# Half of a batch's output projection issued one batch later in a four-batch Mamba block

## What was changed

The `epilogue` that stands beside batch b+1 no longer always issues both halves of one batch's output. Beside batch 1 the two halves of batch 0 stand as before. Beside batch 2 only half 0 of batch 1 is left, at unit 13.6 of the batch where it stood at 9.6. Beside batch 3 stand three halves: half 1 of batch 1 at unit 5.6, then the two halves of batch 2 at units 16.6 and 28.6, where they stood at 9.6 and 18.6. The pace of the steps, the lag and the number of instructions stay the same; the PSUM bank of each shared piece and, where a bank is still held, its position follow from the new positions. The stores of the moved halves and the loads of `xt_sb` behind them move along.

```diff
         def epilogue(front, b):
-            for i in range(DC):
-                put_shared(front + (9.6, 18.6)[i], "o", i, b, 8.2, "dve", pace=1.9)
+
+            if b == 0:
+                work = ((9.6, 0, 0), (18.6, 1, 0))
+            elif b == 1:
+                work = ((13.6, 0, 1),)
+            else:
+                work = ((5.6, 1, 1), (16.6, 0, 2), (28.6, 1, 2))
+            for at_unit, i, of in work:
+                put_shared(front + at_unit, "o", i, of, 8.2, "dve", pace=1.9)
```

## The program it belongs to

```python
ada = einsum('bc,ec->be', silu(c), ada_w) + ada_b
shift, scale, gate = split(ada, 3, axis=1)
xn = layernorm(x) * (1.0 + scale[:, None, :]) + shift[:, None, :]
x_in, z = split(einsum('bsd,ed->bse', xn, in_proj_w), 2)
u = silu(causal_conv(x_in, conv_w, conv_b))              # 4 taps along time
dt_r, B, C = split(einsum('bsd,ed->bse', u, x_proj_w), [64, 80])
dt = softplus(einsum('bsr,dr->bsd', dt_r, dt_proj_w) + dt_proj_b)
# over time, for each channel d and state n
h = h * exp(dt * A) + (dt * u) * B
y = sum over n of h * C
y = (y + u * D_param) * silu(z)
out = x + gate[:, None, :] * einsum('bsd,ed->bse', y, out_proj_w)
```

## The kernel as it stood

| | before |
|---|---|
| time, median of 3 runs | 448.02 us (447.86 to 448.31) |
| the profiled execution's own time | 448.25 us |
| its span | 446.2 us |
| TensorE busy | 428.2 us (96%) |
| VectorE busy | 360.3 us (81%) |
| ScalarE busy | 295.6 us (66%) |
| GpSimd busy | 325.3 us (73%) |
| matmul steps of the output projection, L654 | 33.0 us in 64 records |
| share of the chain that ended last | PE 85%, DVE 6%, ACT 4% |

### Profiler output for the unedited kernel

How to read it: one execution, slowest core, us unless ns; L and a number is a source line. 1 busy time by engine, 2 the same in 40 slices (tenths; PEclk the granted TensorE clock), 3 DMA queues, 4 the chain that set the end, 5 groups by cost and what they waited for, 6 DMA issues and landing times.

```text
span 446.2 us, 9043 instructions
## 1 busy us (share of the span) xinstructions
PE 428.2 (96%) x3652; PEld 312.1 (70%) x3652; DVE 360.3 (81%) x385; ACT 295.6 (66%) x421; POOL 325.3 (73%) x164
## 2 busy tenths in 40 slices
PE   8997999889999999999999999999999999999995
PEld 5544676667677767667687766667778787788774
DVE  2467888987687889898688888898768898899974
ACT  3459987695697754496597755486787678477520
POOL 2014796788589956688679977668769998899970
PEclk9999899999999999999999999999999999999999
DMA  8508510000346600010317700020226710020001
GB/s 278 182 5 357 207 49 1 0 1 6 73 145 203 198 2 21 4 72 4 50 61 227 231 4 2 25 71 1 7 72 193 263 41 25 1 72 1 1 1 47
DMA packets 29112, 35.79 MB, mean 80 GB/s; under 512 B 15184, under 2 KB 17872, under 8 KB 29072
## 3 DMA queue, kind: packets, MB, share of 16 engines
q1 hardware_dynamic: 29072, 35.23, 24.9%
HBM read 30.80 MB, written 4.42 MB: 79 GB/s over the span
## 4 chain that ended last, share of the span: by engine, by line
PE 85%; DVE 6%; ACT 4%; issue 3%; POOL 1%; DVEq 0%; POOLq 0%; ACTq 0%
PE dbu_ps L699 27%; PE y_ps L712 25%; PE work_ps L622 6%; PE work_ps L654 6%; PE work_ps L618 4%; DVE h L943 4%; PE work_ps L627 4%; PE work_ps L637 3%; PE y_ps L679 2%; PE work_ps L645 1%; PE work_ps L570 1%; DVE u L906 1%; PE work_ps L649 1%; POOL prod L547 1%; PE work_ps L611 1%
## 5 line engine op out<-in xcount | busy, mean ns | idle before, releaser
L547 POOL TENSOR_TENSOR prod<-h,c_rep 128x1024 f32<-128x1024 f32 x127 | 299.9, 2376 | 77.2 <-DVE h L943 75.2
L943 DVE TENSOR_TENSOR_SCAN h<-d_a,dbu_ps 128x512 f32<-128x512 f32 x256 | 296.6, 1204 | 56.6 <-PE dbu_ps L699 54.8
L844 ACT ACTIVATE d_a<-dt,a_neg 128x512 f32<-128x512 f32 x256 | 175.5, 718 | 58.1 <-DVE h L943 57.8
L699 PEld LDWEIGHTS dbu_ps<-diag,dtu_rows 64*128 64x128 f32 x2048 | 128.6, 187 | 57.7 <-issue 37.9
L699 PE MATMUL dbu_ps<-diag,dtu_rows 64*128 64x128 f32 x2048 | 152.9, 285 | 6.3 <-DVE h L943 5.2
L712 PE MATMUL y_ps<-ident,prod 128*128 128x128 f32 x1024 | 137.6, 278 | 0.0
L712 PEld LDWEIGHTS y_ps<-ident,prod 128*128 128x128 f32 x1024 | 111.5, 141 | 22.4 <-issue 10.0
L654 PE MATMUL work_ps<-yg_cols,w_out 128*128 128x512 f32 x64 | 33.0, 602 | 2.0 <-ACT yg_cols L826 2.0
L622 PE MATMUL work_ps<-w_z,xn 128*128 128x512 f32 x60 | 31.9, 623 | 0.0
L906 DVE SCALAR_TENSOR_TENSOR u<-work_ps,vec,u 128x511 f32<-128x511 f32 (+2 forms) x36 | 26.5, 737 | 5.9 <-ACT u L794 5.6
L618 PE MATMUL work_ps<-xn,w_x 128*128 128x512 f32 x48 | 25.5, 612 | 0.0
(11 more groups left out here) (96 smaller groups left out, 259.0 us busy)
## 6 DMA issues: line engine op xcount, KB each, us to landing
c_rep<-c_dram SPq DMA_DIRECT2D x32, 512.0 KB, 4.4
diag<-diag_dram SPq DMA_DIRECT2D x48, 128.0 KB, 3.8
x_sb<-in_x_rows SPq DMA_DIRECT2D x4, 512.0 KB, 3.5
xt_sb<-in_x_cols SPq DMA_DIRECT2D x4, 512.0 KB, 3.5
diag_dram<-diag SPq DMA_DIRECT2D x16, 128.0 KB, 7.4
out_cols<-xt_sb SPq DMA_DIRECT2D x8, 256.0 KB, 2.0
diag<-in_ada_w SPq DMA_DIRECT2D x3, 512.0 KB, 6.4
w_x<-in_in_x_w SPq DMA_DIRECT2D x1, 512.0 KB, 6.8
```

The lines of the kernel that those rows point to most:

```text
L547: nc.gpsimd.tensor_tensor(prod[:, g % RP].rearrange("p n t -> p (n t)"), h[:, g % RH].rearrange("p n t -> p (n t)"), c_rep[:, j, :], ALU.m ...
L699: op = nc.tensor.matmul(bank[:, k * P:(k + 1) * P], lhsT=rows[lane, k, :], rhs=diag[lane, (b * SETS + j) % RS, k].rearrange("p t n -> p (t ...
L844: nc.scalar.activation(d_a[:, i % RA, :], dt[:, q % RT, :], ACT.Exp, scale=a_neg[:, a_col:a_col + 1]).then_inc(da_ready, 1)
L943: nc.vector.tensor_tensor_scan(h[:, g % RH, n, :], d_a[:, i % RA, :], dbu, 0.0, ALU.mult, ALU.add).then_inc(scan_done, 1)
```

## Forecast, written ahead of the run

The prediction took TensorE to bound the kernel almost everywhere. It summed 448.02 + 3.44 (last batch) - 2.4 (batch 2) = 449.06, rounded to 449.0 us, with a range of 447.3 to 450.3 us.

## Measured

| | before | after |
|---|---|---|
| median | 447.94 us (447.04 to 448.31, 6 runs) | 450.21 us (449.95 to 452.84, 6 runs) |
| the profiled execution's own time | 448.25 us | 450.14 us |
| its span | 446.2 us | 448.1 us |

The account below looks back on a forecast made before the run.

Parts of the forecast that it names:

- The gain in batch 2: Batch 2: two of four removed output steps give 1.72 us, an ended TensorE wait about 0.65 us; about 2.4 us together.
- The cost in the last batch: Last batch: TensorE is busy throughout, so four added output steps of 0.86 us cost their full length, +3.44 us.
- Two of the steps buy nothing in batch 2: Batch 2, about 289 to 300 us: VectorE is fuller, 9.87 against 8.97 us, so removing two output steps there shortens nothing.
- VectorE gains nothing there: Same stretch of batch 2: half 0's result moves later and replaces the one that leaves, so VectorE gains nothing.
- The wait that would go away: Batch 2, first output step four units later: TensorE no longer waits for the last transpose's copy, about 0.65 us gained.

## Looking back

### Why the prediction was right in direction and wrong in size

The forecast was 449.0 us, 1.06 us more than the 447.94 us of the kernel before; the measured 450.21 us is 2.27 us more, and the stages of the two traces give 2.61 us more. The measured time lies inside the stated range, 0.09 us under its upper end. The direction was right, and so was the outline, a last batch that pays in full and a batch 2 that gives back less. The gain in batch 2 was sized at 2.4 us and is 0.83 us: the prediction left out the banks that convolution taps still hold, and a tap that slipped ahead of a scan.

**The main cause.** Four output steps of 0.86 us went out of batch 2, which got only 0.83 us shorter by it, into the last batch, where their whole length counts. The last batch went from 87.71 to 91.15 us, 3.44 us, exactly 4 x 0.86, and with three of the moved steps left out it went back by 2.58 us. Batch 2 went only from 103.70 to 102.87 us. 3.44 - 0.83 = 2.61 us.

**The cost in the last batch: right.** The prediction charged the full 3.44 us because the chain there is one run of TensorE work. VectorE's full window at 400 us (10.00 of 10 us before, 8.89 after) was no sign that it hid anything: VectorE was level with TensorE, and each added TensorE step lengthened the time.

**Two of the steps buy nothing in batch 2: right.** Two of the steps of the moved half, at 290.53 and 292.58 us, stood in the stretch between ScalarE's copy of the last input projection and VectorE's next gate. That stretch takes 9.32 us in the kernel before, 9.32 us with three of the steps left out, and 9.32 us in the changed kernel once its projections are back in their old slots. The reason given, that VectorE is the fuller engine, is half of it: in the kernel before, VectorE's last scan ends at 297.85 us and ScalarE's SiLU at 297.84 us, both just ahead of the gate at 297.94 us.

**VectorE gains nothing there: right, for another reason.** The prediction let the result of half 0 (the gate and residual operation) fill the place of the one that left. It came earlier, at 283.14 us. What filled the place is a wait: after one exponential ScalarE loads a table and runs SiLU over z, and VectorE's gate waits 0.75 us for it. ScalarE's timeline of the changed kernel (start us, busy us, instruction) shows the chain from 292.37 us to the end of SiLU at about 296.3 us; the gate starts at 296.42 us. The last two lines are the same load and SiLU in the kernel before:

```profile
292.37 0.72 ACT L851 ACTIVATE d_a<-dt,a_neg 128x512 f32<-128x512 f32 x1 [1.04 <-DVE h L950]
293.11 1.28 ACT L733 ACT_TABLE_LOAD   x1
294.40 1.91 ACT L770 ACTIVATE sz<-sz 128x2048 f32<-128x2048 f32 x1
...
294.63 1.28 ACT L726 ACT_TABLE_LOAD   x1
295.93 1.91 ACT L763 ACTIVATE sz<-sz 128x2048 f32<-128x2048 f32 x1
```

In the kernel before, the output operation of 0.64 us ran from 294.89 us, beside that chain, so taking it away freed nothing. The table load takes 1.28 us, and SiLU starts 1.29 us after the load began. The Trainium skill, page "ScalarE: Activation LUTs", section "What ACT_TABLE_LOAD costs", gives about 1283 ns for the load, with which this trace agrees, and adds a drain of about 1380 ns for every switch; that does not show between the load and its neighbours here, where the instruction before ends 0.02 us ahead of it. The measurement decides: this switch took 1.29 us.

**The wait that would go away: wrong.** The prediction credited about 0.65 us for a wait of TensorE on ScalarE's copy ahead of the first output step. That wait of 0.68 us did go, but the step, four units later, takes the PSUM bank of an input projection whose convolution taps are still running, and waits 0.80 us for VectorE. With one tap of each chunk cut to 8 of 510 time steps that wait is gone, and the part of batch 2 up to ScalarE's copy of the last input projection takes 33.72 instead of 34.54 us. The same kind of wait, 1.12 us, ate most of two steps left out of the kernel before, which made batch 2 only 0.60 us shorter. A bank's holder must be read from the new schedule, not from the old trace.

**The slot that slipped: missed.** The prediction took everything but the moved pieces to stay where it was. The bank assignment moved two input projections 0.3 units earlier, and that put one tap ahead of one scan in VectorE's queue. VectorE then waited 1.46 us for the tap's input while the next scan was ready, and the stretch to the gate grew from 9.32 to 10.30 us. With these 0.3 units undone, and the PSUM banks that follow from them, the changed kernel takes 449.33 us instead of 450.21 us and batch 2 is 0.98 us shorter. The Trainium skill, page "Trainium Architecture — The Big Picture", section "Inside one NeuronCore", says that each engine has its own instruction stream and that the engines meet only at semaphores. The trace agrees: a wait at the front of VectorE's stream, 1.46 us, holds back a scan that does not need it.

**The sum.** With short taps in both kernels, the part of batch 2 up to ScalarE's copy of the last input projection goes from 36.12 to 33.72 us, so the credited gain of two steps and a wait, 1.72 + 0.68 = 2.40 us, is there. With whole taps it goes only from 36.34 to 34.54 us, 1.80 us. The taps take back 0.60 us: the changed kernel loses 0.82 us to them in this part, and the kernel before lost 0.22 us already, where an input projection waited for its bank. The slipped tap takes 0.98 us more, and 2.40 - 0.60 - 0.98 = 0.82 us, against the 0.83 us measured.

**How far VectorE is the limit.** With these short taps, batch 2 gains 0.75 us in the kernel before and 1.34 us in the changed one. Taking TensorE work away brings VectorE to the front, but banks held by taps, the order of VectorE's queue and ScalarE's SiLU each set a piece of the stretch; one engine's busy share does not give the gain. Putting half 0 back at its old place changed batch 2 by only 0.14 us, so its new place is not the cause. GpSimd's products make up 6% of the chain that ended last, against 1% before; no run changed them, but the sum closes without them.

### What to carry to other kernels

Before moving work from one stage to another, price it in both: at the source only the steps that stand on the chain count, and each of them may turn into a wait for a buffer; at the destination, if the chain is one engine without a gap, each step costs its length. Where positions and banks are computed, compare the new instruction order on every engine with the old one: a shift of 0.3 units, with nothing added, cost 0.98 us because one waiting instruction passed one that was ready. An engine at 10 of 10 us busy can still be only level with the limit, as VectorE was in the last batch.

### What the runs showed of the hardware

The stages repeat far more closely than the whole: the last batch takes 87.71 or 87.72 us in all traces without added steps and 91.14 or 91.15 us in all with the four, while whole runs of the kernel before spread from 446.06 to 448.59 us. Differences of half a microsecond are read from stages in single traces. The granted clock was 1.00 in all the windows of batch 2 and of the last batch that are shown here.

A part of the spread of whole runs is TensorE's clock during start-up. In the trace of the kernel before, the granted clock is 0.50 from 44.00 to 47.40 us, the level of 1.2 GHz; TensorE had waited 2.38 us for ScalarE up to 42.74 us, and four matmul records of the z projection then take 3.29 us. In the trace of the changed kernel with short taps the same wait of 2.38 us stands at the same place, the clock stays at 1.00, the four records take 1.98 us, and the first chunk takes 24.91 us, where it takes 26.55 us in the kernel before. What decided between the two is open. Of 29 runs of the kernel before, the 22 with a mean granted clock of 0.996 have a median of 447.83 us, and the two with 1.000 took 446.06 and 446.39 us. So two medians are compared fairly only with the granted clock of their runs beside them.
